# Sums of q2, k2 and kv over the pairs: from GpSimd to VectorE

**Profile.** One profiled execution on the slowest core, in us unless ns is written; L12 is line 12 of the kernel. 1 busy time (PEld: TensorE's weight loads), 2 busy tenths in 40 slices (PEclk: granted clock), 3 DMA queues, 4 the chain that ended last, 5 costly groups with the idle time before them and its releaser, 6 DMA issues. The chain is left out here.

```text
span 1355.7 us, 18866 instructions
## 1 busy us (share of the span) xinstructions
PE 1044.1 (77%) x6999; PEld 607.3 (45%) x6999; DVE 778.2 (57%) x1257; ACT 561.1 (41%) x922; POOL 142.0 (10%) x125
## 2 busy tenths in 40 slices
PE   0024888785349767679999999697997989985998
PEld 0014777675334323234555555243544545442443
DVE  7998776746472335453222111177677767276995
ACT  5552646556675453344233223343111111105774
POOL 0000245341000000001111110112011010000000
PEclk9996999897569878779999999898898989997999
DMA  2213455383995543345988888747224131012665
GB/s 79 93 47 94 99 105 102 87 168 120 273 272 157 156 152 113 108 140 149 186 179 179 176 180 157 257 152 234 59 81 91 47 78 35 29 44 49 127 132 131
DMA packets 217287, 173.40 MB, mean 128 GB/s; under 512 B 171568, under 2 KB 171952, under 8 KB 216688
## 3 DMA queue, kind: packets, MB, share of 16 engines
q1 hardware_dynamic: 193088, 100.88, 32.6%
q10 hardware_dynamic: 18432, 52.70, 13.1%
q0 software_dynamic: 5680, 18.62, 4.9%
HBM read 100.79 MB, written 25.95 MB: 93 GB/s over the span
## 5 line engine op out<-in xcount | busy, mean ns | idle before, releaser
L604 PE MATMUL fr_ps<-mo_experts,mo_xT 128*128 x936 | 147.6, 315 | 3.4 <-DMA mo_xT<-mo_xg 3.4
L458 PE MATMUL fr_ps<-s_G,s_E 128*64 128x64 f32 x1024 | 46.8, 270 | 129.7 <-DVE s_E L1031 129.7
L100 PE MATMUL fr_ps<-xn,shared_weights 128*128 128x512 f16 (+1 forms) x432 | 113.8, 428 | 37.2 <-ACT mo_si L875 34.5
L485 PE MATMUL fr_ps<-at_xT,at_W 128*128 128x256 f16 x1152 | 136.5, 283 | 5.7 <-DMA at_xT<-at_xr 5.7
L485 PEld LDWEIGHTS fr_ps<-at_xT,at_W 128*128 128x128 f16 x1152 | 115.7, 101 | 23.8 <-issue 6.0
L604 PEld LDWEIGHTS fr_ps<-mo_experts,mo_xT 128*128 128x128 f16 x936 | 91.9, 98 | 58.2 <-issue 4.3
L1349 DVE SCALAR_TENSOR_TENSOR mo_sir<-fr_ps,mo_expert_factors,mo_sir 128x352 f32<-128x352 f32 x39 | 22.8, 584 | 151.6 <-PE fr_ps L604 151.6
L458 PEld LDWEIGHTS fr_ps<-s_G,s_E 128*64 128x64 f32 x1024 | 44.3, 179 | 132.2 <-issue 88.5
L1740 PE MATMUL li_ps<-li_px,li_W 128*128 128x512 f16 x384 | 88.7, 394 | 8.2 <-ACT li_qk L1544 8.2
L100 PEld LDWEIGHTS fr_ps<-xn,shared_weights 128*128 128x128 f16 (+1 forms) x432 | 46.4, 110 | 101.8 <-issue 35.3
L434 POOL DMA_INDIRECT mo_xg<-x_rows,mo_lst x39 | 37.3, 956 | 479.7 <-DVE mo_experts L1128 316.3
(11 more groups left out here) (323 smaller groups left out, 1844.2 us busy)
## 6 DMA issues: line engine op xcount, KB each, us to landing
mo_wn<-in_mo_wn ACTq DMA_DIRECT2D x42, 512.0 KB, 4.4
mo_raw<-in_mo_e ACTq DMA_DIRECT2D x32, 352.0 KB, 3.0
tile_rows<-mo_y SPq DMA_DIRECT2D x39, 256.0 KB, 2.8
ffn_weights<-in_ff_w ACTq DMA_DIRECT2D x32, 256.0 KB, 2.7
li_fw<-in_ff_w SPq DMA_DIRECT2D x32, 256.0 KB, 2.6
mo_raw<-in_mo_e ACTq DMA_DIRECT2D x16, 384.0 KB, 3.1
shared_weights<-mo_shared_parts SPq DMA_DIRECT2D x1, 4352.0 KB, 18.2
h_rows<-up_h SPq DMA_DIRECT2D x16, 256.0 KB, 4.2
```

Of the source, the lines that this page charges most:

```text
L100: mm = nc.tensor.matmul(ps[0:rows, m], SW[:, a, f], x[:, b, kc], start=(kc + i == 0), stop=(kc == QD - 1 and i == 2))
L458: mm = t_.matmul(hp[half:half + 64, w, g // 2], Et[:, w, g, :], Gx[:, w, g], start=(n == 0), stop=(n == 1), skip_group_check=True)
L485: mm = t_.matmul(dst, W[:, m, a, kc, fc * P:fc * P + P], x[:, b, kc], start=(kc + n == 0), stop=(kc == QD - 1 and n == 2), skip_group_chec ...
L604: mm = t_.matmul(bank, xTr[i % 3][:, a, kc], AR[:, bass.ds(e, 1), b, f].squeeze(1), start=(kc + n == 0), stop=(kc == QD - 1 and n == 2))
```

**Starting point.**

| what | us |
|---|---|
| median of 3 runs | 1359.93 (1358.86 to 1360.56) |
| profiled execution, its own time | 1357.49 |
| span of the profiled execution | 1355.7 |
| VectorE busy, whole span | 778.2 (57%) |
| GpSimd busy, whole span | 142.0 (10%) |
| GpSimd: each of its 12 `at_v` products (line 421), mean | 1.49 |
| GpSimd: each of its 12 `at_v` additions (line 425), mean | 1.63 |
| VectorE: the two low parts of a pair at 140.58 us, GpSimd idle | 1.29 |
| TensorE in 130 to 280 us: waits for the factors of a step | 3.55 to 10.9 each |

**Computes.**

```python
def _L0_attn_ref(x, W, b):
    qkv = x @ W + b
    q, k, v = jnp.split(qkv, 3, axis=-1)
    qn = q / jnp.linalg.norm(q, axis=1, keepdims=True)
    kn = k / jnp.linalg.norm(k, axis=1, keepdims=True)
    kv = jnp.sum(kn * v, axis=1, keepdims=True)
    return qn * kv

h = _L0_tok_ref(x, L0_tok_log_dt, L0_tok_log_w_real, L0_tok_w_imag, 512)
h = h + _L0_attn_ref(_layernorm(h, axis=-1), L0_attn_W, L0_attn_b)
h = h + _L0_ffn_ref(_layernorm(h, axis=-1), ...)
h = h + _L1_attn_ref(_layernorm(h, axis=-1), ...)
h = h + _L1_ffn_ref(_layernorm(h, axis=-1), ...)
```

**Modification.** The loop over the pairs leaves GpSimd's program. VectorE gets it as a function `sums(i, half)`, called at three places: half 1 of pair i-3 after the norm of pair i-1 and before the factors of the odd step; half 0 of pair i-2 after the low parts of pair i-1; and half 1 of pair 6 within the low parts of the shared weights.

```diff
@@ block.gpsimd
-            for i in range(NPAIR - 1):
-                for half in range(2):
-                    f = slice(2 * half, 2 * half + 2)
-                    pool.wait_ge(s_sq[half], i + 1)
-                    if i == 0:
-                        g.tensor_tensor(acc3[:, 2, f], kq[:, half], vq[:, half], ALU.mult).then_inc(s_ac[half], 1)
-                        continue
-                    pool.wait_ge(s_ac[half], i)
-                    g.tensor_tensor(vq[:, half], kq[:, half], vq[:, half], ALU.mult).then_inc(s_kv[half], 1)
-                    g.tensor_tensor(acc3[:, 0, f], acc3[:, 0, f], q2[:, half], ALU.add)
-                    g.tensor_tensor(acc3[:, 1, f], acc3[:, 1, f], k2[:, half], ALU.add)
-                    pool.wait_ge(s_kv[half], i)
-                    g.tensor_tensor(acc3[:, 2, f], acc3[:, 2, f], vq[:, half], ALU.add).then_inc(s_ac[half], 1)
@@ block.vector
+            def sums(i, half):
+
+                f = slice(2 * half, 2 * half + 2)
+                dve.wait_ge(s_sq[half], i + 1)
+                if i == 0:
+                    v.tensor_tensor(acc3[:, 2, f], kq[:, half], vq[:, half], ALU.mult).then_inc(s_ac[half], 1)
+                    return
+                dve.wait_ge(s_ac[half], i)
+                v.tensor_tensor(vq[:, half], kq[:, half], vq[:, half], ALU.mult).then_inc(s_kv[half], 1)
+                v.tensor_tensor(acc3[:, 0, f], acc3[:, 0, f], q2[:, half], ALU.add)
+                v.tensor_tensor(acc3[:, 1, f], acc3[:, 1, f], k2[:, half], ALU.add)
+                dve.wait_ge(s_kv[half], i)
+                v.tensor_tensor(acc3[:, 2, f], acc3[:, 2, f], vq[:, half], ALU.add).then_inc(s_ac[half], 1)
+
             for i in range(NPAIR + 1):
                 if i < NPAIR:
                     step(2 * i)
@@
                 if i:
                     pair_means(i - 1)
                     pair_norm(i - 1)
+                if 3 <= i <= NPAIR:
+                    sums(i - 3, 1)
                 if i == 1:
                     qkv_low(0)
                 if i < NPAIR:
@@
                 if i == 1:
                     qkv_low(1)
                     qkv_low(2)
+                if 2 <= i <= NPAIR:
+                    sums(i - 2, 0)
@@
             for j in range(11):
                 low(j)
+                if j == 2:
+                    sums(NPAIR - 2, 1)
             last_sums(0)
```

**Predicted.** The prediction took TensorE's 3.56 us wait for the odd step's factors to end last and so set the round of about 26 us. Its terms, 12 + 2.8 + about 1, some 15 to 16 us, gave 1375.5 us, range 1368 to 1381 us.

**After the run.** New time over old: 1.0079, so slower.

| | before | changed |
|---|---|---|
| median | 1359.39 us (4 runs, 1357.04 to 1360.56) | 1369.66 us (4 runs, 1368.6 to 1371.36) |
| ratio, 95% interval | | 1.0079 (1.0061 to 1.0097) |
| profiled execution: own time, span | 1357.49, 1355.7 us | 1371.36, 1369.6 us |
| VectorE busy | 778.2 us | 783.5 us |
| GpSimd busy | 142.0 us | 67.6 us |

The account below looks back on a forecast made before the run.

Parts of the forecast that it names:

- the main term: Half-1 sums between norm and factors of the odd step lengthen the round in full: together 12 us.
- The three terms of the sum: 12 us for half-1 sums before the factors, 2.8 us in the last round, about 1 us for its other sums.
- Half 0 costs nothing: Between low parts and next turn: 4.2 us given back against 2.8 us added, the gain only becoming slack.
- The price of a group of sums: Four 128x512 operations on VectorE between norm and odd-step factors, 0.69 us each, take about 2.8 us with issue gaps.
- The last round: Half-1 sums of pair 5 delay pair 7's low parts and the transposed input TensorE waits for: another 2.8 us.
- The small terms: Last round's other sums fall into waits or cost about a microsecond; TensorE's lower clock allowed up to 0.5 us a round.

**Why the prediction was right, and which terms were off.**

Forecast were 1375.5 us (1368 to 1381); measured were 1369.66 us, 10.3 us above the kernel before where 15 to 16 us were summed. The direction and the mechanism of the main term were right. The three terms of the sum were all too large, by 1.8, 2.8 and 1 us, so the result lies near the low end of the range.

**The main cause.** The four sums of half 1 stand on VectorE between the norm of a pair and the factors of the odd step, and TensorE has nothing to do until those factors come. Its wait grew from 3.56 to 5.97 us in four rounds and to 4.15 us in the first, 10.2 us together, which agrees with the measured loss of 10.3 us (its interval is 8.3 to 13.2 us). With the same 50 operations on VectorE, but these sums moved forward into VectorE's 4.4 us wait for ScalarE's root, the kernel took 1358.26 us beside 1357.22 us for the kernel before (ratio 0.9997, 0.9973 to 1.0021). With half 1 alone on VectorE the loss was 0.95% (0.61 to 1.29%), with half 0 alone nothing (ratio 0.9991, 0.9973 to 1.0009).

**Half 0 costs nothing: right.** It was said that VectorE gets back about 4.2 us a round from GpSimd's absence, spends it in part on half 0, and that both end in slack before the next turn. The low parts fell from 3.33 to 1.29 us, and VectorE's wait for the turn rose from 0.87 to 2.82 us in the round read, and by 1.2, 2.8 and 0.7 us in the round before it and the two behind it. What is given back off the path stays off the path.

**The price of a group of sums: 2.8 us forecast, 2.4 measured.** The forecast took 0.69 us an operation and gaps as in the sums of the last pair, which start 0.73 us apart because each waits for a semaphore of the one before. In the new groups, where none waits for the one just before it, the operations start 0.60 us apart, closer than their recorded length of 0.68 to 0.69 us. Five groups then cost 0.6 + 4 x 2.4 = 10.2 us, not 12. The spacing was there to read in the kernel before: its two low parts of a pair, of the same size and with no semaphore of each other between them, take 1.29 us together. The Trainium skill, "VectorE: DVE Perf Modes", section "The DRAIN you can't avoid", holds that chaining operations without semaphores saves nothing, though it also says that a next operation that is not held starts earlier; here the operations without a wait between them started 0.13 us closer together, and the measurement decides.

**The last round: 2.8 us forecast, nothing measured.** The step that failed is that the half-1 sums of pair 5, which stand before the low parts of pair 7, would delay the transposed input that TensorE waits 5.74 us for, and that all of this delay would be kept. The low parts did come later, 11.7 us after the last turn's start where it had been 9.5 us, but the input was no longer what ended last. Two things are seen in the traces. First, TensorE came to the input later, held at the diagonal of the norms for 7.15 us instead of 2.52: the half-0 sums of pair 6 now stand before that diagonal on VectorE, and the forecast had them fall into waits. Second, the transposes had been issued into busy DMA queues, behind three loads of shared weights, 4.4 us after the first of these in the kernel before and 6.6 us after it in the changed one; in the kernel before they landed 13.8 us after issue, in the changed kernel 8.5 us (DMA views of 291 to 310 us and of 302 to 320 us, median time to landing):

```profile
at_xT<-at_xr SPq DMA_TRANSPOSE x2, 13.8
```
```profile
at_xT<-at_xr SPq DMA_TRANSPOSE x2, 8.5
```

The first is enough by itself. With half 0 alone on VectorE, and with half 1 summed in the wait for the root, the low parts came 9.5 us after the last turn's start as before the change, and the transposes landed 12.7 and 13.0 us after issue; TensorE was held at the diagonal for 6.93 us and did not wait for the input. It came to the products of pair 7 some 27 us after the last turn's start (21 us in the kernel before), and by that time the input had landed in the kernel before too. The second is weaker than the two rows make it look: with only the last round's sums on VectorE the transposes were also issued 6.6 us after the first load and took 11.1 us. That the busy queues made them slow is argued; no run changed the loads alone.

The wait at the diagonal cost nothing in its turn, as ScalarE came to its last squares of k 49.3 us after the last turn's start in both kernels. Before, it got there behind the late input; in the changed kernel TensorE waited 0.93 us for ScalarE on the way. So one path took the place of another that is about as long. The stretch from the last turn to the next stage's first product took 60.27 us after and 60.28 us before; that they agree so closely is chance, as it took 58.2 to 61.2 us in the four kernels of the experiments. With only the last round's sums on VectorE it was 59.5 us, and the whole kernel lost nothing (ratio 0.9997, 0.9974 to 1.002). A wait that a row shows before a change is not a term that every later start adds to: what else ends near it has to be asked too.

**The small terms.** About 1 us was allowed for the other sums of the last round, and up to 0.5 us a round for TensorE's clock. Neither came. After waits of 5.97 us the odd steps took 3.60 to 3.74 us in three rounds and 3.34 us in the fourth; after 3.56 us they had taken 2.85 to 3.74 us. Together the five odd steps took 18.1 us where they had taken 17.1 us, but the q, k and v products behind them took 41.8 us, where they had taken 43.3 us, so the longer waits cost nothing visible beyond themselves.

**What to carry to other kernels.**

When work moves to an engine that hands work round in a ring, ask of each place in its order what waits for the next instruction there. The same four operations cost 2.4 us a round in front of the factors and nothing 5.5 us earlier, in the engine's own wait for a neighbour. Relief from contention counts only where the relieved operations are on the path, and a wait that a row shows may vanish when a wait in front of it grows.

**What the runs showed of the hardware.**

Even small operations of VectorE can be held up beside GpSimd. In the kernel before, three clamps and masks of 128x3 elements ran while GpSimd added 128x512 (timeline, VectorE and GpSimd):

```profile
295.94 1.27 POOL L422 TENSOR_TENSOR at_sums<-at_sums,at_q 128x512 f32<-128x512 f32 x1
296.30 0.94 DVE L1112 TENSOR_SCALAR at_m<-at_m 128x3 f32<-128x3 f32 x1 [3.09 <-ACT at_m L735]
297.17 1.26 POOL L423 TENSOR_TENSOR at_sums<-at_sums,at_k 128x512 f32<-128x512 f32 x1
297.27 1.19 DVE L1113 TENSOR_SCALAR at_pw<-at_m 128x3 int32<-128x3 int32 x1
298.39 1.26 POOL L425 TENSOR_TENSOR at_sums<-at_sums,at_v 128x512 f32<-128x512 f32 x1
298.49 0.18 DVE L1114 RECIPROCAL at_ws<-at_pw 128x3 f32<-128x3 f32 x1
298.70 0.98 DVE L1115 TENSOR_SCALAR at_ws<-at_ws 128x3 int32<-128x3 int32 x1
```

In the changed kernel, with GpSimd idle, the same three took 0.17 us each:

```profile
307.77 0.17 DVE L1116 TENSOR_SCALAR at_m<-at_m 128x3 f32<-128x3 f32 x1 [0.88 <-ACT at_m L721]
307.98 0.17 DVE L1117 TENSOR_SCALAR at_pw<-at_m 128x3 int32<-128x3 int32 x1
...
308.39 0.17 DVE L1119 TENSOR_SCALAR at_ws<-at_ws 128x3 int32<-128x3 int32 x1
```

Each of the held ones ends 0.03 us after one of GpSimd's additions: 297.24 after 297.21, 298.46 after 298.43 and 299.68 after 299.65 (start plus length). The reciprocal between them took 0.18 us beside GpSimd and was not held. The collision also goes the other way: GpSimd's product took 2.94 us beside VectorE's factor products and 1.27 us alone.

The Trainium skill, "SBUF — State Buffer", section "Who interferes with whom", says that VectorE and GpSimd share a port pair, that beside a VectorE operation in a two-port mode the one that issues first keeps the pair for its whole length while the other blocks, and names `tensor_scalar` and operations with two SBUF inputs among those that can contend. The trace agrees: a 0.17 us operation became as long as what was left of GpSimd's 1.26 us one. That VectorE's operation was in a two-port mode is not shown by a row.
